# Mixing the five sources of the delta output on VectorE alone

**Profiler page.** How to read it: one execution, slowest core, us unless ns; L and a number is a source line. 1 busy time by engine, 2 the same in 40 slices (tenths; PEclk the granted TensorE clock), 3 DMA queues, 4 the chain that set the end, 5 groups by cost and what they waited for, 6 DMA issues and landing times. The chain is left out here.

```text
span 5706.6 us, 109341 instructions
## 1 busy us (share of the span) xinstructions
PE 4458.0 (78%) x39865; PEld 2811.5 (49%) x39865; DVE 3845.1 (67%) x9053; ACT 2405.8 (42%) x4553; POOL 1815.5 (32%) x2360
## 2 busy tenths in 40 slices
PE   4699999688860875676866589999565999788998
PEld 3122222366430874445744344544353777566776
DVE  6688888576867335886788467775685555575553
ACT  3478887410530124440022166666222444223443
POOL 2455554211437001331144344442343110262110
PEclk9699999888985568667977699999777999888999
DMA  1222222000341543000000222222000000000001
GB/s 43 52 44 50 51 54 37 6 2 9 131 146 44 154 104 77 33 22 11 1 0 0 36 54 57 55 58 35 1 0 20 1 0 0 1 1 1 0 0 30
DMA packets 211004, 202.78 MB, mean 36 GB/s; under 512 B 26115, under 2 KB 188543, under 8 KB 209967
## 3 DMA queue, kind: packets, MB, share of 16 engines
q1 hardware_dynamic: 210607, 197.46, 14.7%
HBM read 119.15 MB, written 72.88 MB: 34 GB/s over the span
## 5 line engine op out<-in xcount | busy, mean ns | idle before, releaser
L534 DVE TENSOR_REDUCE rotary_maxima<-rotary_ps_s 128x1 f32<-128x512 f32 x1024 | 644.1, 682 | 123.0 <-PE rotary_ps_s L697 121.2
L782 ACT ACTIVATE rotary_probs<-rotary_ps_s 128x512 f32<-128x512 f32 x1024 | 552.4, 596 | 133.0 <-PE rotary_ps_s L721 130.5
L534 DVE TENSOR_REDUCE alibi_maxima<-alibi_ps_s 128x1 f32<-128x128 f32 (+3 forms) x1024 | 451.3, 484 | 230.5 <-PE alibi_ps_s L705 223.8
L2209 DVE SCALAR_TENSOR_TENSOR x<-moe_ps_out,moe_weights,x 128x128 f32 (+1 forms) x1024 | 285.5, 344 | 460.8 <-PE moe_ps_out L2250 433.3
L2250 PEld LDWEIGHTS moe_ps_out<-w_moe_w,moe_hidden 128*128 128x128 f32 x4096 | 495.2, 192 | 108.7 <-issue 80.9
L2250 PE MATMUL moe_ps_out<-w_moe_w,moe_hidden 128*128 128x128 f32 x4096 | 500.6, 275 | 0.0
L2299 ACT ACTIVATE moe_hidden<-moe_ps_hidden,w_moe_b 128x512 f32<-128x512 f32 x512 | 345.5, 687 | 362.0 <-PE moe_ps_hidden L2237 350.3
L2237 PE MATMUL moe_ps_hidden<-moe_z,w_moe_w 128*128 128x512 f32 x1024 | 490.3, 602 | 0.0
L782 ACT ACTIVATE alibi_probs<-alibi_ps_s 128x512 f32<-128x512 f32 (+3 forms) x1024 | 394.6, 440 | 209.6 <-PE alibi_ps_s L729 207.2
L217 POOL TENSOR_TENSOR moe_rstd<-moe_meanvar,eps 128x4 f32<-128x4 f32 x64 | 12.8, 201 | 907.6 <-DVE moe_meanvar L190 907.6
L697 PE MATMUL rotary_ps_s<-rotary_k_stack,rotary_q_stack 64*128 64x512 bf16 x1024 | 250.7, 405 | 49.6 <-DMA rotary_k_stack<-rotary_parts 25.0
(11 more groups left out here) (489 smaller groups left out, 10416.4 us busy)
## 6 DMA issues: line engine op xcount, KB each, us to landing
rotary_parts<-rotary_part SPq DMA_DIRECT2D x96, 128.0 KB, 2.2
rotary_q_stack<-rotary_parts SPq DMA_DIRECT2D x192, 64.0 KB
rotary_k_stack<-rotary_parts SPq DMA_DIRECT2D x192, 64.0 KB
convolve_bands<-in_filters SPq DMA_DIRECT2D x192, 64.0 KB, 2.6
alibi_parts<-alibi_part SPq DMA_DIRECT2D x96, 128.0 KB, 2.2
alibi_q_stack<-alibi_parts SPq DMA_DIRECT2D x192, 64.0 KB
alibi_k_stack<-alibi_parts SPq DMA_DIRECT2D x192, 64.0 KB
delta_kq<-convolved SPq DMA_DIRECT2D x16, 512.0 KB, 3.6
```

Source lines behind the costliest of these rows:

```text
L534: v.tensor_reduce(maxima[:, blk, 2 * pair + two:2 * pair + two + 1], ps_s1[(j - 1 + u) % 3][:, 0:keys_of(blk)], AXIS.X, ALU.max).then_inc( ...
L782: nc.scalar.activation(probs[u % 8][:, 0:T - lo], ps_s2[(j - 2 + u) % 3][:, 0:T - lo], ACT.Exp).then_inc(s.exp_made, 1)
L2209: v.scalar_tensor_tensor(xb, ps_out[e % 2][:, b:b + 1, :], weights[par][:, b, e:e + 1], xb, ALU.mult, ALU.add).then_inc(s.added, 1)
```

**Starting point.**

| What | Value |
| --- | --- |
| Median of the timed runs | 5708.88 us |
| The profiled execution's span | 5706.6 us |
| VectorE (DVE) busy, whole span | 3845.1 us (67%) |
| GpSimd (POOL) busy, whole span | 1815.5 us (32%) |
| The 16 rounds of mixing | from 2229.6 to about 2575.6 us |
| VectorE busy from 2230 to 2410 us | 152.68 of 180.00 us |
| ScalarE (ACT) busy there | 85.75 us |
| TensorE (PE) busy there | 120.64 us, mean granted clock 0.68 of full |
| GpSimd busy there | 63.57 us |

**Reference program.**

```python
w_ctx = f + scale * p[..., :4]
w_val = scale * p[..., 4:5]
o = w_ctx[..., 0:1] * short + w_ctx[..., 1:2] * long_ + w_ctx[..., 2:3] * wide + w_ctx[..., 3:4] * delta_out + w_val * v
o = o * jax.lax.rsqrt(jnp.mean(o * o, -1, keepdims=True) + 1e-05) * onorm_w
return o.reshape(b, Ll, HID) @ o_w.T
```

**Modification.** GpSimd's two multiplications and its addition go away, with its two tiles `pool_mix`. VectorE does all five multiplications, into five tiles `dve_mix`, and four additions in place of three. The first two additions stand behind one another without a wait between them. Waits on GpSimd's sum become waits on VectorE's own steps.

```diff
-            mix = Chain(dve, s.mix_steps, 7)
+            mix = Chain(dve, s.mix_steps, 10)
...
-                for f in range(3):
-                    mix.did(v.tensor_tensor(heads(dm[f][:]), heads(y[:, :, f, :]), of(f), ALU.mult))
-                dve.wait_ge(s.mix_steps, 7 * i + 3)
-                mix.then(v.tensor_tensor(dm[0][:], dm[0][:], dm[1][:], ALU.add))
+                sources = [y[:, :, f, :] for f in range(3)] + [dv[par][:, :, n, :] for n in range(2)]
+                for f in range(5):
+                    mix.did(v.tensor_tensor(heads(dm[f][:]), heads(sources[f]), of(f), ALU.mult))
+                dve.wait_ge(s.mix_steps, 10 * i + 4)
+                mix.did(v.tensor_tensor(dm[0][:], dm[0][:], dm[1][:], ALU.add))
+                mix.then(v.tensor_tensor(dm[2][:], dm[2][:], dm[3][:], ALU.add))
                 mix.then(v.tensor_tensor(dm[0][:], dm[0][:], dm[2][:], ALU.add))
-                dve.wait_ge(s.pool_mixed, i + 1)
-                mix.then(v.tensor_tensor(dm[0][:], dm[0][:], pm[0][:], ALU.add))
+                mix.then(v.tensor_tensor(dm[0][:], dm[0][:], dm[4][:], ALU.add))
...
-            def mixes(i, par):
-                pool.wait_ge(s.gate_steps, 8 * i + 8)
-                at_least(pool, s.mix_steps, 7 * i)
-                for n in range(2):
-                    g.tensor_tensor(heads(pm[n][:]), heads(dv[par][:, :, n, :]),
-                                    weights[:, :, :, 3 + n].unsqueeze(3).broadcast_to([P, BLK, GH, DH]), ALU.mult).then_inc(s.pool_steps, 1)
-                pool.wait_ge(s.pool_steps, 2 * i + 2)
-                g.tensor_tensor(pm[0][:], pm[0][:], pm[1][:], ALU.add).then_inc(s.pool_mixed, 1)
...
-            pipelined(pool, k.seqs, [(3, mixes), (3, mix_scale)])
+            pipelined(pool, k.seqs, [(3, mix_scale)])
...
-                at_least(act, s.pool_mixed, i - 1)
+                at_least(act, s.mix_steps, 10 * (i - 1))
```

More of the change, by code:

```diff
@@ L1680, in delta_output @@
                    "stats_transposed statsT_ready hidden_done hidden_ready logits_done gate_steps exp_made weights_made "
-                   "pool_steps pool_mixed dve_mixed mix_steps mix_squared mix_rs_steps mix_rs normed normed_transposed "
+                   "mix_steps mix_squared mix_rs_steps mix_rs normed normed_transposed "
                    "normedT_ready out_done added ln_exp")
@@ L1695, in delta_output @@
     inv_temp, floor, scale = ph.sb("inv_temp", [P, GH * 5]), ph.sb("floor", [P, GH * 5]), ph.sb("scale", [P, GH * 5])
-    pm = [ph.sb(f"pool_mix{j}", [P, BLK, C]) for j in range(2)]
-    dm = [ph.sb(f"dve_mix{j}", [P, BLK, C]) for j in range(3)]
+    dm = [ph.sb(f"dve_mix{j}", [P, BLK, C]) for j in range(5)]
     square_m, ssm = ph.sb("square_m", [P, BLK, C]), ph.sb("ssm", [P, BLK * GH])
@@ L1770, in gates @@
                 gate.then(v.reciprocal(top[:], top[:]))
-                at_least(dve, s.pool_mixed, i)
+                at_least(dve, s.mix_steps, 10 * i)
                 gate.then(v.tensor_tensor(flat5(weights), flat5(e5), spread(top), ALU.mult))
@@ L1809, in _ @@
             g = nc.gpsimd
-            def mixes(i, par):
-                pool.wait_ge(s.gate_steps, 8 * i + 8)
-                at_least(pool, s.mix_steps, 7 * i)
-                for n in range(2):
-                    g.tensor_tensor(heads(pm[n][:]), heads(dv[par][:, :, n, :]),
-                                    weights[:, :, :, 3 + n].unsqueeze(3).broadcast_to([P, BLK, GH, DH]), ALU.mult).then_inc(s.pool_steps, 1)
-                pool.wait_ge(s.pool_steps, 2 * i + 2)
-                g.tensor_tensor(pm[0][:], pm[0][:], pm[1][:], ALU.add).then_inc(s.pool_mixed, 1)
             def mix_scale(i, par):
-                pool.wait_ge(s.mix_steps, 7 * i + 7)
+                pool.wait_ge(s.mix_steps, 10 * i + 10)
                 for n, (const, op) in enumerate(((k.per_channel, ALU.mult), (k.eps, ALU.add), (k.minus_half, ALU.pow))):
@@ L1922, in mix_squares @@
             def mix_squares(i, par):
-                act.wait_ge(s.mix_steps, 7 * i + 6)
+                act.wait_ge(s.mix_steps, 10 * i + 9)
                 a(square_m[:], dm[0][:], ACT.Square).then_inc(s.mix_squared, 1)
```

**Forecast.** The prediction took VectorE to set the phase's pace, busy 152.68 of 180.00 us, with mixing on the path. Mixing of 5.85 us instead of 6.81 us saves 0.96 us a round, 15.4 us over 16 rounds: 5693 us, range 5682 to 5704 us.

**After the run.** About level: a run takes 0.42% less time than it did.

| | before | after |
| --- | --- | --- |
| First measurement, median of four runs each | 5707.50 us | 5677.21 us (5675.86 to 5691.68) |
| its ratio | | 0.9958, 95% interval 0.9942 to 0.9974 |
| Second measurement, 21 runs of before and 10 of after | 5699.62 us | 5685.84 us |
| its ratio | | 0.9971, 95% interval 0.9959 to 0.9982 |
| Phase `delta_output` in the first profiles | 390.2 us | 375.8 us |

The kernel is faster. The second, larger measurement puts the gain at 0.3% (0.0029 x 5699.62 = 16.5 us; its medians differ by 13.8 us). It is 14.4 us shorter in one pair of profiles and 13.2 us in the other.

The account below looks back on a forecast made before the run.

Parts of the forecast that it names:

- VectorE and GpSimd hold each other up while both mix: In the mixing: a VectorE addition takes 1.63 us beside GpSimd and 0.69 us alone, multiplications 1557 and 691 ns.
- The likeliest class: Whole kernel: faster by over 0.2%, chance 0.66, against 0.29 for within 0.2% and 0.05 for slower.
- The rival: VectorE's mixing: broadcast weights and strided sources make multiplications long; round about 2 us longer, 5741 us; slower by over 0.2%: 0.05.
- 0.96 us forecast: Mixing of one round: 0.96 us less than before, over 16 rounds 15.4 us.
- forecast at 5.85 us: Mixing to the squaring: five multiplications and first addition 3.66 us, other three additions 2.19 us, against 6.81 us before.
- The waited step of 0.73 us: VectorE's mixing: each of the last three additions, which wait, comes at 0.73 us, 2.19 us together.
- the unwaited one of 0.61 us: VectorE's mixing: five multiplications and the first addition, without a wait, come at 0.61 us each, 3.66 us together.
- ScalarE and TensorE follow the squaring of the mix: After the mixing: their next work hangs on ScalarE's squaring, which waits 4.84 us, so shorter mixing shortens the round.
- a wait for ScalarE: In the changed phase: such a wait may partly catch the saving; a reason given for the range, without its own size.
- the spread of three runs: Whole kernel: the timed runs alone differ by 13 us, a reason given for the range.

**Why the prediction was right, and what the time still holds.**

The prediction said 5693 us, 15.4 us less than before, because VectorE and GpSimd hold each other up while both mix. The direction and the cause were right. The size was right too for the phase that the change touches, which became 14.4 and 13.2 us shorter in two pairs of profiles. The first median of 5677.21 us still fell 4.8 us below the range of 5682 to 5704 us; the larger measurement, 5685.84 us, lies in it. The likeliest class, faster by over 0.2% with a chance of 0.66, came out with 0.29%, though the interval of 0.18 to 0.41% just reaches below that line.

**The cause.** Taking GpSimd's three operations away let VectorE's own fall from 1.56 and 1.63 us to 0.69 us. With GpSimd's work put back as a shadow whose result no mixing used, the same three multiplications went from 1.90 to 3.65 us and the kernel from 5685.84 to 5735.17 us. That it is the other engine's activity, and not the broadcast weights or the strides, is thereby shown and not only argued. The rival, that the operands make the multiplications long, was priced at 2 us a round and 5741 us in all. That sum left out the fourth addition, another 0.61 us; with it the rival would have come to about 2.6 us a round and 5751 us. The multiplications of the two moved sources took 0.68 us each, so it was refuted either way.

**The sum of a round.** Before, the mixing took 6.81 us. With VectorE's part run while GpSimd stood still, the same six operations took 4.10 us: being held up cost 6.81 - 4.10 = 2.71 us. The three operations that VectorE takes over, with the shorter step between two additions, brought it to 5.78 us: they cost 1.68 us. The net is 1.03 us a round, for 0.96 us forecast; the whole mixing was forecast at 5.85 us. The waited step of 0.73 us and the unwaited one of 0.61 us held: chaining the additions again cost 0.12 us a round.

**That the mixing is on the path.** It was said that ScalarE and TensorE follow the squaring of the mix, so that the round shortens with it. It did: the rounds became 0.91 to 1.04 us shorter (most of them 21.94 us for 22.87), but for two, and VectorE's wait for the exponentials kept its 2.1 us a round. Leaving out two sources cut another 2.4 us off the mixing and off most rounds. In the ten rounds that the program runs in a loop 0.1 us of the 1.03 us is lost: the idle time ahead of the first multiplication of the gate weights, where a wait on GpSimd's sum became a wait on VectorE's own steps, grew from 0.03 to 0.13 us. In the six written out one by one it stays at 0.03 us. Why the wait costs more in the loop wasn't tested. So the forecast of 0.96 us a round came close partly because two small misses cancel.

**What was missed inside the phase.** From the first squaring to the last there are 15 rounds, for which the forecast of 0.96 us each makes 14.4 us; 12.8 us were saved. The forecast feared a wait for ScalarE; it was one for TensorE. Two rounds of the changed kernel are 22.66 and 22.60 us long. There the granted clock had fallen to 0.50, TensorE's 1.2 GHz level, in the stretch of the changed kernel:

```profile
2459.00:2481.00 22.00, 19.51 (x56) 12.05 (x55) 18.17 (x28) 10.29 (x14) 3.35 (x3) 0.50 0.08 26
```

and its timeline shows a wait that other rounds don't have:

```profile
2479.36 1.11 PE L1865 MATMUL delta_out_ps_oT<-ident,delta_out_mixed 128*128 128x128 f32 x4
...
2480.52 0.69 ACT L1921 ACTIVATE delta_out_oT<-delta_out_ps_oT,w_g_onorm 128x512 f32<-128x512 f32 x1 [6.60 <-PE delta_out_ps_oT L1865]
...
2481.26 2.08 PE L1870 MATMUL delta_out_ps_out<-w_d_wo,delta_out_oT 128*128 128x128 f32 x8 [0.78 <-ACT delta_out_oT L1921]
...
2483.55 0.69 DVE L1804 TENSOR_TENSOR x<-x,delta_out_ps_out 128x512 f32 x1 [0.92 <-PE delta_out_ps_out L1870]
```

VectorE waits 0.92 us for the output product. The kernel before had a round at the same clock of 0.50 without that wait, since its mixing ended later:

```profile
2465.00:2488.00 23.00, 18.46 (x50) 11.30 (x51) 19.35 (x26) 10.94 (x14) 8.06 (x6) 0.50 0.05 15
```

```profile
2487.43 2.08 PE L1879 MATMUL delta_out_ps_out<-w_d_wo,delta_out_oT 128*128 128x128 f32 x8 [0.86 <-ACT delta_out_oT L1930]
...
2489.95 0.69 DVE L1804 TENSOR_TENSOR x<-x,delta_out_ps_out 128x512 f32 x1 [0.16 <-DVE delta_out_ssm L1792]
```

The shorter mixing had used up the slack that hid a slow TensorE. Two rounds gave back some 0.7 us each, which is the missing 1.5 us; a second profile of the changed kernel has two such rounds as well (22.96 and 22.65 us), and two of the kernel before have none, though the first of them holds one stretch of 37.5 us at the lower clock and the second two. Why the clock fell in those rounds isn't settled.

**What was missed outside the phase.** The range was set by the phase's sum and the spread of three runs, 13 us. A longer series of the same kernel spread over 33 us (5685.35 to 5718.56 us). One phase that the change doesn't touch, the attention with rotary, took 901.4 to 920.3 us in the twelve profiles of this study, the longer the more short falls of TensorE's clock lay in it (none to five). So the first medians differed by 30 us where ten runs against 21 gave 13.8 us by their medians and 16.5 us by the ratio. The step that failed is the width of the range: the spread of three runs stood for the spread of the kernel.

**What to carry to other kernels.**

A row whose maximum is twice its minimum at the same shape, with GpSimd busy beside it, was the mark of this contention here. Price GpSimd's help by both engines' rows: here its 3.4 us of lone work cost VectorE 2.71 us, while VectorE does the same work in 1.68 us. GpSimd's multiplications cost VectorE nothing beside a reduction, which reads one tile, so that is where to try such work; look first whether its buffers are still free there. Here they weren't: moved there, GpSimd held a buffer so long that the kernel took 5744.64 us.

After such a gain, look for the next wait on the same path. Here the exponentials, taken before a copy that nobody needed as soon, gave some 25 us more (350.8 us for 376 to 380 us in the phase), about twice the change itself.

**What the runs showed of the hardware.**

VectorE and GpSimd slow each other, and together they take nearly as long as one behind the other: 6.81 us at the same time, 7.84 us in turn. A multiplication of 128x512 in float32 with both inputs in SBUF takes 0.69 us on VectorE alone and 1.56 us beside GpSimd; on GpSimd it takes 1.07 us alone and 1.52 us beside VectorE. With both at work each engine finished one multiplication every 1.48 us, a little under the two lone ones in turn, 0.61 + 1.07 = 1.68 us. The Trainium skill, page "SBUF — State Buffer", section "Who interferes with whom", says that a VectorE instruction with two SBUF inputs contends with a GpSimd instruction that reads SBUF, and that a reduction on this chip never does. The traces agree with both: with GpSimd's work moved beside the reductions, GpSimd's multiplication of 1.07 us and the reduction of 1.74 us that ran around it kept their lone durations, while the scaling of the mix, with two inputs, took 1.55 us for 0.69 us where it met the same work.

The same section says of VectorE's two-port modes that whoever issues first blocks the other fully, and in general that issue order decides who blocks. The traces agree for these operations as well, instruction by instruction. With GpSimd's three operations added to the changed kernel, the engine whose first multiplication began ahead kept its lone duration: VectorE 0.69 us in eleven rounds, GpSimd 1.07 us in five. (In a few rounds of the kernel before both began within 0.005 us of each other, and there it was VectorE that kept it.) Behind the first one the two engines take strict turns. In all 16 rounds of the kernel before, VectorE's next operation ends 0.55 us after GpSimd's, GpSimd's next multiplication 0.93 us after VectorE's and its addition 1.12 us after. In one round the ends lie at 2413.22 (VectorE), 2414.15 (GpSimd), 2414.70, 2415.63, 2416.18, 2417.30 and 2417.85 us. So in a stream of instructions both pay, by 0.87 us on VectorE and 0.45 us on GpSimd for a multiplication, each waiting out the other's whole instruction.
